# GpSimd in place of VectorE computes the shift of the last layer normalisation

**Profiler page.** One profiled execution on the slowest core, in us unless ns is written; L12 is line 12 of the kernel. 1 busy time (PEld: TensorE's weight loads), 2 busy tenths in 40 slices (PEclk: granted clock), 3 DMA queues, 4 the chain that ended last, 5 costly groups with the idle time before them and its releaser, 6 DMA issues.

```text
span 321.7 us, 6037 instructions
## 1 busy us (share of the span) xinstructions
PE 282.9 (88%) x2044; PEld 190.2 (59%) x2044; DVE 232.3 (72%) x546; ACT 152.2 (47%) x276; POOL 150.5 (47%) x160
## 2 busy tenths in 40 slices
PE   8687898899888999789987988677899999979994
PEld 4474554676557667457744655543666666635882
DVE  0849656399966898966898176866888888775375
ACT  1820485226965237944259642620135556862034
POOL 2003023320144573771764626787778877884000
PEclk9999999999999999999999999999999999998998
DMA  7789907299997531271882529996959998667993
GB/s 240 275 210 352 303 4 195 67 291 273 373 385 226 143 124 63 85 215 49 259 335 78 152 64 286 333 324 171 267 156 204 158 160 149 70 75 128 374 365 104
DMA packets 46127, 65.01 MB, mean 202 GB/s; under 512 B 5871, under 2 KB 32236, under 8 KB 46098
## 3 DMA queue, kind: packets, MB, share of 16 engines
q1 hardware_dynamic: 38272, 55.16, 55.3%
q0 software_dynamic: 7104, 8.93, 14.3%
q10 hardware_dynamic: 722, 0.53, 0.6%
HBM read 35.75 MB, written 27.84 MB: 198 GB/s over the span
## 4 chain that ended last, share of the span: by engine, by line
PE 47%; DVE 20%; issue 12%; ACT 8%; POOL 5%; DMA 5%; SPq 2%; POOLq 0%; DVEq 0%; ACTq 0%
PE M L1514 14%; PE O L1514 14%; PE SB L1514 8%; DVE nmax L1066 8%; PE SA L1514 5%; POOL xin_d L594 3%; DMA acc_d<-xp_t,idx_out 3%; ACT probs L725 2%; DMA middle<-router 2%; PE O L2039 2%; SPq L413 1%; ACT early L725 1%; DVE xp L1059 1%; POOL acc_d L689 1%; DVE xmax L1057 1%
## 5 line engine op out<-in xcount | busy, mean ns | idle before, releaser
L594 POOL DMA_INDIRECT xin_d<-row,idx_slot x48 | 47.5, 990 | 26.4 <-issue 12.6
L689 POOL DMA_INDIRECT acc_d<-xp_t,idx_out x28 | 43.3, 1547 | 10.1 <-issue 6.1
L1514 PE MATMUL M<-middle 128*128 128x256 f32 (+3 forms) x144 | 27.1, 369 | 4.7 <-DMA middle<-router 1.4
L1514 PEld LDWEIGHTS M<-middle 128*128 128x128 f32 (+1 forms) x144 | 19.4, 189 | 12.0 <-issue 6.0
L1514 PE MATMUL M<-ones_sq 128*128 128x512 bf16 x89 | 24.9, 404 | 1.4 <-POOL mhalf L546 1.4
L648 POOL TENSOR_TENSOR early<-early 128x1024 f32<-128x1024 f32 x3 | 6.4, 2145 | 38.1 <-ACT early L735 38.1
L1514 PE MATMUL SA<-early 96*128 96x256 bf16 (+1 forms) x128 | 19.4, 274 | 3.2 <-DVE nmax L1066 1.8
L1514 PE MATMUL SB<-early 96*128 96x256 bf16 (+1 forms) x128 | 19.3, 273 | 2.5 <-DVE middle L1012 0.6
L1066 DVE TENSOR_REDUCE nmax<-SB 128x4 f32<-128x1024 f32 x16 | 19.5, 1218 | 2.5 <-PE SB L1514 2.5
L1066 DVE TENSOR_REDUCE nmax<-SA 128x4 f32<-128x1024 f32 x16 | 19.4, 1215 | 2.3 <-PE SA L1514 2.3
L1514 PE MATMUL O<-middle,early 128*128 128x256 f32 (+1 forms) x96 | 19.9, 353 | 0.6 <-DVE middle L1106 0.6
(11 more groups left out here) (308 smaller groups left out, 689.4 us busy)
## 6 DMA issues: line engine op xcount, KB each, us to landing
acc_d<-zeros SPq DMA_DIRECT2D x3, 2048.0 KB, 17.3
early<-early SPq DMA_DIRECT2D x46, 128.0 KB
xin_d<-zeros SPq DMA_DIRECT2D x1, 5136.0 KB, 18.3
early<-acc_d SPq DMA_DIRECT2D x20, 256.0 KB, 5.9
early<-wgu SPq DMA_DIRECT2D x12, 384.0 KB, 4.2
middle<-wgu SPq DMA_DIRECT2D x12, 384.0 KB, 9.1
gu_sb<-wgu SPq DMA_DIRECT2D x8, 384.0 KB, 7.4
early<-wd SPq DMA_DIRECT2D x12, 192.0 KB, 3.0
```

The costliest lines, as they stand in the source:

```text
L594: nc.gpsimd.indirect_dma_start(xin_d, bass.IndirectOffsetOnAxis(ap=idx[:, t, k:k + 1], axis=0), rows[:, t, 0:ROW], None, bounds_check=SLOT ...
L689: nc.gpsimd.indirect_dma_start(acc_d[p % CHAINS], bass.IndirectOffsetOnAxis(ap=idx_out[:, p:p + 1], axis=0), yw[:, p % YRING, :], None, bo ...
L1514: return nc.tensor.matmul(o, l, r, start=start, stop=stop)
```

**Old kernel.**

- median of 3 runs: 323.83 us (323.0 to 327.95)
- the profiled execution's own time: 323.63 us
- its span: 321.7 us
- busy PE / DVE / ACT / POOL: 88% / 72% / 47% / 47%
- `row_shift`'s shift, L1495 (DVE, 128x1): 0.21 us
- `halves_added`, L1480 (DVE, 128x512): 0.68 us, 8 times
- `row_normalized`, L976 (ACT, 128x256): 0.56 us
- last statistics begin / last product ends: 317.43 / 317.40 us

**Task.**

```python
def _layernorm(x, axis=-1, eps=1e-05):
    m = jnp.mean(x, axis=axis, keepdims=True)
    v = jnp.var(x, axis=axis, keepdims=True)
    return (x - m) / jnp.sqrt(v + eps)

x = _layernorm(x + attn(x, ...))
x = _layernorm(x + xattn(x, ctx, ...))
# _moe: xin[eid, slot] = x[tok]; h = silu(xin @ wg) * (xin @ wu); out = h @ wd
#       y = zeros((T, H)).at[tok].add(w * out[eid, slot])
x = _layernorm(x + _moe(x, ...))
```

**Patch.** The reciprocal stays on VectorE (`row_scale`) and signals a semaphore of its own. The product mean x reciprocal x -1 becomes a GpSimd instruction in a loop over the 8 tiles, after GpSimd's last scatter and memset. ScalarE waits for both semaphores. To free a semaphore for this, `first_key` and `mbias`, both signalled by VectorE in a fixed order, become one, `prepared`, with the counts of the waits adapted.

```diff
@@ gpsimd, at its end
             nc.gpsimd.memset(mhalf[:, 0:1], -0.5).then_inc(S["zeroed"], 1)
+            def row_shift(t):
+                pool.wait_ge(S["fstat"], 2 * t + 2)
+                pool.wait_ge(S["frstd"], t + 1)
+                nc.gpsimd.tensor_scalar(fshift[:, t:t + 1], fmv[:, t, 0:1], frstd[:, t:t + 1], -1.0, ALU.mult, ALU.mult
+                                        ).then_inc(S["fshift"], 1)
+
+            for t in range(TILES):
+                row_shift(t)
@@ scalar
             def row_normalized(t):
-                act.wait_ge(S["fshift"], 2 * t + 2)
+                act.wait_ge(S["frstd"], t + 1)
+                act.wait_ge(S["fshift"], t + 1)
@@ vector
-            def row_shift(t):
+            def row_scale(t):
                 dve.wait_ge(S["fstd"], t + 1)
-                nc.vector.reciprocal(frstd[:, t:t + 1], fstd[:, t:t + 1]).then_inc(S["fshift"], 1)
-                dve.wait_ge(S["fstat"], 2 * t + 2)
-                dve.wait_ge(S["fshift"], 2 * t + 1)
-                nc.vector.tensor_scalar(fshift[:, t:t + 1], fmv[:, t, 0:1], frstd[:, t:t + 1], -1.0, ALU.mult, ALU.mult
-                                        ).then_inc(S["fshift"], 1)
+                nc.vector.reciprocal(frstd[:, t:t + 1], fstd[:, t:t + 1]).then_inc(S["frstd"], 1)
...
                 if i >= 2:
-                    row_shift(i - 2)
+                    row_scale(i - 2)
```

More of the change, by code:

```diff
@@ L330, in build @@
         S = {n: ctx.enter_context(nc.semaphore(n)) for n in PER}
-        for n in ("consts", "wqk_in", "wv_in", "w_in", "par_in", "ctx_in", "gates", "setup", "zeroed", "first_key",
-                  "zero_out", "mbias", "once_mm", "xk_ev", "xv_ev", "xv_blk", "k_rows", "fold",
+        for n in ("consts", "wqk_in", "wv_in", "w_in", "par_in", "ctx_in", "gates", "setup", "zeroed",
+                  "zero_out", "prepared", "once_mm", "xk_ev", "xv_ev", "xv_blk", "k_rows", "fold",
                   "hot", "sent_mm", "whole", "idx_out", "gt_mm", "xin", "gu_mm", "htanh",
                   "hgate", "hid", "hid_mm", "hid_ev", "wd_mm", "yw", "fpair", "fstat", "fshift",
-                  "fstd", "belongs", "yparts", "total", "fout", "stored", "passed"):
+                  "fstd", "frstd", "belongs", "yparts", "total", "fout", "stored", "passed"):
             S[n] = ctx.enter_context(nc.semaphore(n))
@@ L989, in _ @@
             dve.wait_ge(S["consts"], 16)
-            nc.vector.tensor_copy(keycol[:], con[:, CONST["key"]]).then_inc(S["first_key"], 1)
+            nc.vector.tensor_copy(keycol[:], con[:, CONST["key"]]).then_inc(S["prepared"], 1)
             def setup():
@@ L1000, in setup @@
                 dve.wait_ge(S["ctx_in"], 48)
-                nc.vector.tensor_copy(maskf[:], maskc[:]).then_inc(S["mbias"], 1)
+                nc.vector.tensor_copy(maskf[:], maskc[:]).then_inc(S["prepared"], 1)
             def mask_bias():
-                nc.vector.tensor_scalar(mbias[:], maskr[:], -1.0, -NEG, ALU.add, ALU.mult).then_inc(S["mbias"], 1)
+                nc.vector.tensor_scalar(mbias[:], maskr[:], -1.0, -NEG, ALU.add, ALU.mult).then_inc(S["prepared"], 1)
             def setup_values():
-                dve.wait_ge(S["mbias"], 1)
+                dve.wait_ge(S["prepared"], 2)
                 for b in range(B):
@@ L1158, in rows @@
                         need(dve, "slotted", b - 1)
-                    dve.wait_ge(S["first_key"], 1)
+                    dve.wait_ge(S["prepared"], 1)
                     nc.vector.tensor_copy(row[:, :, KEY], keycol[:]).then_inc(S["keycol"], 1)
@@ L1780, in iteration @@
                     pe.wait_ge(S["xk_ev"], 1)
-                    pe.wait_ge(S["mbias"], 2)
+                    pe.wait_ge(S["prepared"], 3)
                     pe.wait_ge(S["xv_blk"], 2)
```

**Estimate beforehand.** The prediction took the closing ring of VectorE and TensorE as the bound, with VectorE setting the pace for tiles 4 to 7. Ring -0.6 us plus hand-over 0.1 us made -0.5 us: 323.3 us, between 322.5 and 324.4.

**Outcome.** New time over old: 1.0061, so slower.

The changed kernel takes 327.10 us (median of 12 runs, 325.79 to 327.79); the kernel before takes 325.18 us in 12 runs. The ratio is 1.0061, with a 95% interval of 1.0039 to 1.0083: about 2.0 us slower (1.3 to 2.7). The kernel before had taken 323.83 us in its first three runs, on which the forecast of 323.3 us was built; with twelve its median is 1.35 us higher, so the change is read from the difference to 325.18. The profiled execution took 326.63 us, its span is 324.8 us against 321.7 us.

What follows compares the result with a forecast made beforehand.

Steps and rivals of the forecast that it cites:

- the last tiles would pass at TensorE's pace of 1.3 us: Tiles 4 to 7: moving the 0.21 us shift off VectorE cuts each 1.52 us step to about 1.3 us.
- this gains 0.6 us: Three steps, tile 3 to 4, 4 to 5 and 5 to 6, were to gain 0.2 us each.
- The faster ring: Last ten microseconds: tiles circle between VectorE and TensorE; the step was to fall from 1.52 to about 1.3 us.
- handing the last shift from VectorE to GpSimd costs 0.1 us: Last tile: the path from VectorE to GpSimd and on to ScalarE was estimated 0.1 us longer than before.
- a term that the sum left at nothing: End of the kernel, after the last normalisation: the sum -0.6 + 0.1 us held no term for it.
- The way to the other side that was named: VectorE and GpSimd slow each other: ring keeps its 1.52 us step, last hand-over costs 0.4 us, giving 324.2 us.

**Why the prediction was wrong.**

The prediction was 0.5 us faster; the kernel became 2.0 us slower (1.3 to 2.7). The main cause is GpSimd's drain, the instruction that closes the engine's stream at the end of the program and that all engines then wait for. Where it is the first drain after the scatters, it is over only 5.6 to 5.9 us after GpSimd's last instruction. Before, that instruction was a memset that ended at 293.8 us, and the drain was over at 299.7 us. With the change it is the last tile's shift, at 318.95 us, and the drain ends at 324.6 us, while SyncE had seen the last store land and was ready at 321.5 us: SyncE's wait there grew from 0.2 to 3.3 us. Shown three ways: the old kernel with nothing but a late 0.10 us memset on GpSimd became 2.7 us slower (ratio 1.0084, 1.0043 to 1.0125); the changed kernel without that drain came to a ratio of 0.9975 (0.9944 to 1.0006); and with one more drain in GpSimd's idle time, ahead of the shifts, to 0.9992 (0.9961 to 1.0022).

- **The forecast that the last tiles would pass at TensorE's pace of 1.3 us in place of VectorE's 1.52 us: right.** Where no load was in the way, with the shifts of tiles 0 to 4 on GpSimd and again with all eight and the extra drain, all four steps between the last five statistics took 1.29 to 1.30 us.
- **The forecast that this gains 0.6 us: only at times.** The four steps took 5.90 us in the kernel before and 5.18 us in those two kernels, 0.72 us less. They took 5.78 us in the profiled execution of the change and 5.70 us in that of the change without the closing drain, because VectorE waited 0.58 and 0.50 us for a load of the accumulators. The faster ring can run into the loads, which the prediction did not look at.
- **The forecast that handing the last shift from VectorE to GpSimd costs 0.1 us: somewhat too low.** No row stood behind that estimate. From the last statistics to the end of the last normalisation it is 2.26 us (change without the closing drain) against 2.09 us before, so 0.17 us; 0.06 us of it is the shift itself, 0.27 us long on GpSimd and 0.21 us on VectorE.
- **The step that failed is a term that the sum left at nothing without a reason: that the time from the last normalisation to the end stays as it was.** It went from 2.2 to 5.2 us. The prediction followed GpSimd's new work only to ScalarE, its reader, and not to the end of GpSimd's own stream. There stood a drain that had been over 21.7 us before SyncE was ready.
- **The way to the other side that was named, the two engines slowing each other, was not the cause.** GpSimd's shifts did lengthen under VectorE's additions, to as much as 0.68 us, but the additions stayed at 0.67 to 0.69 us and the last shifts ran alone in 0.27 us.

The terms come near the measured time: an exposed drain of 3.1 us and a hand-over of 0.2 us, less 0.1 to 0.7 us from the ring, give 2.6 to 3.2 us; the interval of the runs is 1.3 to 2.7 us. The lower end agrees with it, and single profiled executions cannot decide the rest. The runs by themselves put the closing drain at about 2.8 us, the distance between the ratios 1.0061 and 0.9975. Without the drain the ratio of 0.9975 means 0.8 us faster (from 1.8 faster to 0.2 slower): the 0.5 us that was forecast fits in it, but is not proved by it.

**What to carry to other kernels.**

An engine's stream ends with closing work of its own, and an engine that falls idle early hides it. Before giving such an engine work near the end, look up when its closing drain ends and how long it takes after the last instruction (5.6 us here, on GpSimd behind scatters), and compare that with when the last store lands. Where GpSimd must work to the last, an explicit drain in its idle time pays the price ahead: it took out the loss here, at no cost that could be measured (0.9992, 0.9961 to 1.0022).

**What the runs showed of the hardware that was not expected.**

**The drain's length hardly depends on how long ago the scatters were.** It was over 5.9 us after GpSimd's last instruction in the kernel before, and 5.8 us after it with the extra drain, where that instruction directly followed the last scatter. It was 5.6 us in three executions where the last scatter's instruction had ended 22 to 25 us earlier (the changed kernel, the kernel before with a late memset, and the changed kernel with five of the eight shifts on GpSimd). Behind an earlier drain the closing one took 0.38 us, 0.1 us of it past the last shift. At the start of the program, ahead of any scatter, GpSimd's drain took 0.17 us:

```profile
L2175 POOLq DRAIN  x1: 169/169/169, 0.3 to 0.3; - x1
```

The Trainium skill ("PSUM — Partial Sum Buffer", section "Engine vs sequencer instructions") says that a drain waits for the engine to go fully idle. By the trace GpSimd had nothing but one 0.27 us instruction left, so most of the 5.6 us is something that the trace does not show as an instruction; what it is stays open.

**GpSimd can wait for the end of a VectorE addition.** In the changed kernel, timeline of the two engines:

```profile
310.58 0.69 DVE L1490 TENSOR_TENSOR early<-early 128x512 f32<-128x512 f32 x1
310.73 0.68 POOL L700 TENSOR_SCALAR early<-early 128x1 f32<-128x1 f32 x1 [1.48 <-DVE early L1502]
...
312.17 0.67 DVE L1490 TENSOR_TENSOR early<-early 128x512 f32<-128x512 f32 x1
...
312.42 0.56 POOL L700 TENSOR_SCALAR early<-early 128x1 f32<-128x1 f32 x1 [1.01 <-DVE early L1502]
```

A shift of one column, 0.27 us alone, took 0.68 and 0.56 us when it began during an addition, and ended 0.14 us after the addition did both times (311.41 against 311.27, 312.98 against 312.84), whatever time it had begun. A third, begun during an addition at 315.59 us, did the same (316.24 against 316.10). One that began at 314.01 us, 0.11 us ahead of an addition, took its 0.27 us. That looks like a lock and not like shared speed. The Trainium skill ("SBUF — State Buffer", section "Who interferes with whom") says that a VectorE instruction with two inputs in SBUF contends with a GpSimd instruction that reads SBUF; this trace agrees. It delayed the normalisations of middle tiles only, where ScalarE had time to spare.
